# LSTM products of periods 1 and 2 on unsplit fp32 operands, with another order of loads and of work

### What does this kernel compute?

```python
x = x + _L0_gnn_ref(_layernorm(x), adj, ...)      # x: 32 x 256 x 128, adj: 256 x 256
x = x + _L0_ffn_ref(_layernorm(x), ...)

# _L0_gnn_ref
h = relu(einsum('ts,bsh->bth', adj, x @ Wg0 + bg0))
h = relu(einsum('ts,bsh->bth', adj, h @ Wg1 + bg1))
for p in range(1, 5):                              # windows of p tokens
    nw = T // p
    wins = h[:, :nw * p, :].reshape(B * nw, p, 128)
    last = lstm_last(Wih[p-1], Whh[p-1], bih[p-1], bhh[p-1], wins)   # gates i, f, g, o
    h[:, arange(nw) * p + (p - 1), :] = last
# _L0_ffn_ref: one of 32 experts for each token
idx = argmax(xf @ router_w.T + router_b)
out = relu(relu(xf @ W1[idx] + b1[idx]) @ W2[idx] + b2[idx])
```

### What does the change do?

Streams 0 to 5 (periods 1 and 2) multiply the raw fp32 weights by unsplit fp32 states, one fp32 matmul in place of three fp32r passes; that is 34 products on 256 columns. The high and low parts of `hin`, `hp` and of the first hidden state of period 2 are no longer made; `hb`'s even tokens are split once, high on ScalarE and low on GpSimd. `lw_raw` has memory of its own (`x2T` and `xn2` now lie on `x_t` and `h1`), and the splits of the weights of periods 1 and 2 go. The expert weights are loaded in two parts, between those of the LSTM. The first warming matmuls go from 11 to 4, and 14 short ones on zeros are put between the first units; the orders of all four engines are new.

```diff
+def is_split(k, i):
+
+    return k == REST or (k >= PAIR0 and i == 1)
...
-        "warm t0 wc t1 bb t2 t3 w0 w1 w3 y0 y3 y1 w2 z3 z1 y2 a1 z0 a3 X10 a0 X30 z2 X00 a2 X20 X40 X50 Et0 X41 H41 X51 "
-        "Ex0 H51 El0 Ew01 Ew00 X60 Eo0 X61 Et1 Eb00 Eb01 H61 Eb02 Ex1 X62 El1 H62 Eb03 Eo1 Eq00 Eq01 Eb10 X63 Et2 Eb11 "
-        "X64 H64 Eq02 Ex2 Eq03 X65 H65 El2 Eb12 Eb13 X66 H66 Eo2 Eq10 Eq11 Eb20 Eq12 Et3 Eb21 Eq13 Eb22 Eb23 Ex3 Eq20 "
-        "Eq21 El3 Eq22 Ew30 Eq23 Eo3 Ew31 Eb30 Eb31 Eb32 Eb33 Eq30 Eq31 Eq32 Eq33",
+        "warm fi26 bb wc fi26 fi26 fi26 t0 fi26 fi26 fi26 t1 w0 t2 w1 t3 y0 w2 y1 w3 z0 z1 y2 y3 a0 a1 z3 X00 a3 X10 z2 "
+        "X30 a2 X20 X40 X50 Et0 X41 H41 X51 Ex0 H51 Ew01 El0 Ew00 X60 Eo0 X61 Et1 Eb00 Eb01 H61 Eb02 Ex1 X62 El1 H62 Eq00 "
+        "Eb03 Eo1 Eq01 Eq02 Eb10 Eq03 X63 Et2 Eb11 X64 H64 Eb12 Ex2 X65 El2 H65 Eq10 Eb13 X66 H66 Eo2 Eq11 Eq12 Eb20 Eb21 "
+        "Et3 Eq13 Eb22 Eq20 Eq21 Ex3 Eb23 El3 Eq22 Ew31 Ew30 Eo3 Eq23 Eb30 Eb31 Eb32 Eb33 Eq30 Eq31 Eq32 Eq33",
...
-        "ls0 ls1 ls3 eb0 w0 w1 w3 ls2 lw0 eb1 eb2 eb3 eb4 w2 z1 z3 lw1 lw2 b1 z0 a1 lw5 lw3 a3 lw4 lw6 C10 a0 C30 z2 K10 "
-        "K30 C00 a2 L10 K00 L30 L00 C20 K20 L20 C40 Es0 K40 C50 L40 En0 K50 C41 L50 Ex0 K41 L41 Ep0 C51 Eg0 Ec0 Er0 K51 "
-        "L51 Eh0 C60 K60 Es1 L60 Em00 En1 C61 Ex1 K61 Ep1 L61 Eg1 Ec1 Em01 Er1 Eh1 C62 Em02 K62 L62 Em03 Em10 C63 Es2 K63 "
-        "L63 Em11 En2 C64 K64 L64 Ex2 Ef0 Ep2 C65 K65 Eg2 Em12 Ec2 L65 Er2 Eh2 Em13 C66 K66 L66 Es3 Em20 Em21 En3 Ef1 "
-        "Em22 Ex3 Em23 Ep3 Eg3 Ec3 Er3 Eh3 Ef2 Em30 Em31 Em32 Em33 Ef3",
+        "ls0 ls1 w0 w1 ls2 eb0 ls3 eb1 w2 eb2 eb3 w3 z1 z0 z3 C00 z2 C10 lw3 C30 K10 K00 K30 C20 eb4 K20 C40 Es0 C50 K40 "
...
+        lw_raw = sb("lw_raw", [P, 7, 4 * P])
...
-        lw_raw = gact[:, :, :, :].rearrange("p u q n -> p (u q n)")[:, 0:len(LSTM_WEIGHTS) * 4 * P].rearrange("p (j g) -> p j g", g=4 * P)
...
-        hin_hi, hin_lo = hi_lo("hin", [P, GB, T])
+        hin = sb("hin", [P, GB, T])
...
-        hp_hi, hp_lo = hi_lo("hp", [P, GB, 2, T // 2])
+        hp = sb("hp", [P, GB, 2, T // 2])
...
-        N_WARM = 11
+        N_WARM = 4
...
+                if p == 1:
+                    sp.dma_start(ew_raw[:, 0:W2_AT], expert_w_d[:, 0:W2_AT]).then_inc(ew_loaded[0], 16)
+                elif p == 2:
+                    sp.dma_start(ew_raw[:, W2_AT:R_AT + E], expert_w_d[:, W2_AT:R_AT + E]).then_inc(ew_loaded[1], 16)
+                    sp.dma_start(xT[:, :], xT_d).then_inc(xT_loaded, 16)
...
+                whole = s == 0
+                if p <= 2:
+                    pe.wait_ge(lw_loaded[p - 1], 16)
+                    if p == 1:
+                        pe.wait_ge(gnn_hi[k], 3)
+                        pe.wait_ge(gnn_lo[k], 2)
+                        r = hin[:, k, :]
+                    else:
+                        if whole:
+                            for b in range(batches(k).start, batches(k).stop):
+                                pe.wait_ge(hf_ready[b], 1)
+                        r = hp[:, batches(k), s, :]
+                    for q in products_of(k, s):
+                        gate_is_free(k, i, q)
+                        o = gate_ps(k, i, q)
+                        mm = nc.tensor.matmul(o if p == 1 else o.rearrange("p (b w) -> p b w", b=PAIR), lw_raw[:, w, q * P:q * P + P], r,
+                                              start=whole or gate_place(k, q)[1] == 0, stop=whole)
+                        if whole:
+                            mm.then_inc(gate_ready[k], 1)
+                    return
...
+                if p == 2:
+                    pe.wait_ge(lw_loaded[1], 16)
+                    pe.wait_ge(hf_ready[k], i)
+                    for q in products_of(k, s):
+                        nc.tensor.matmul(gate_ps(k, i, q), lw_raw[:, w, q * P:q * P + P], hf[:, u // 2, 0:N],
+                                         start=False, stop=q in (O_, G_)).then_inc(gate_ready[k], 1)
+                    return
...
+                    for b in range(GB):
+                        act.wait_ge(hf_ready[b], 1)
+                    hi_of(hb_hi[:, 0::2, :], even_of_p1()).then_inc(even_made[0], 1)
...
-                        for j in range(raw_weights_under(int(name[1]))):
-                            act.wait_ge(lw_lo_made[j], 1)
...
-                    dve.wait_ge(gnn_hi[b], 3)
-                    relu_lo_of(hin_lo[:, b, :], bank[2 * b + 1][:, 0:T], hin_hi[:, b, :]).then_inc(gnn_lo[b], 1)
...
-                if (k, i) not in HI_ON_SCALAR:
+                if k < PAIR0:
+                    nc.vector.tensor_tensor(whole, shaped(o), shaped(c), ALU.mult).then_inc(hf_ready[k], 1)
+                    return
+                if is_split(k, i) and (k, i) not in HI_ON_SCALAR:
```

More of the change, by code:

```diff
@@ L61, with splits_until @@
 HI_ON_SCALAR = []
+def is_split(k, i):
+    return k == REST or (k >= PAIR0 and i == 1)
+def splits_until(k, i):
+    return sum(is_split(k, n) for n in range(i + 1))
 def batches(k):
@@ L161 @@
     "PE":
[4 rows of a table removed]
[4 rows of a table added]
     "ACT":
[3 rows of a table removed]
[3 rows of a table added]
     "DVE":
[5 rows of a table removed]
[5 rows of a table added]
     "Pool":
-        "const lp0 mask lp1 gbias lp3 lp2 e11 e13 e10 e12 ev0 ev1 p0 ew0 e20 e30 e23 e21 e22 e31 ew1 ew2 p1 e4 ew3 p2 p3",
+        "const lp0 lp1 lp2 lp3 gbias ew2 ew0 mask ew1 e11 e13 e10 e20 e12 ew3 p0 ev1 e30 e23 e21 e22 e31 p1 e4 p2 p3",
 }
@@ L238, in gnn_lstm_moe @@
         yz, h1 = sb("yz", [P, GB, T]), sb("h1", [P, GB, T])
-        hin_hi, hin_lo = hi_lo("hin", [P, GB, T])
+        hin = sb("hin", [P, GB, T])
         hb_hi, hb_lo = hi_lo("hb", [P, T, GB])
-        hp_hi, hp_lo = hi_lo("hp", [P, GB, 2, T // 2])
+        hp = sb("hp", [P, GB, 2, T // 2])
         hs_hi, hs_lo = hi_lo("hs", [P, 2, WIDEST])
         gact = sb("gact", [P, 4, 4, WIDEST])
-        lw_raw = gact[:, :, :, :].rearrange("p u q n -> p (u q n)")[:, 0:len(LSTM_WEIGHTS) * 4 * P].rearrange("p (j g) -> p j g", g=4 * P)
         cell, tc = sb("cell", [P, 4, WIDEST]), sb("tc", [P, 4, WIDEST])
         ig, fc, hf = (sb(name, [P, 2, WIDEST]) for name in ("ig", "fc", "hf"))
-        h_of_p1 = sb("h_of_p1", [P, GB, T])
         h_of_p2 = sb("h_of_p2", [P, 2, HALF // 2])
@@ L252, in gnn_lstm_moe @@
         h_of_p4 = sb("h_of_p4", [P, T // 4 * GB])
-        x2T = sb("x2T", [P, TOK])
+        x2T = x_t[:, :, :].rearrange("p b t -> p (b t)")
         st2 = sb("st2", [P, TILES, 6])
@@ L258, in gnn_lstm_moe @@
         rs2 = sb("rs2", [P, TILES])
-        xn2 = sb("xn2", [P, TILES, P])
+        xn2 = h1[:, :, :].rearrange("p b (j d) -> p (b j) d", d=P)
         xn2T_hi, xn2T_lo = hi_lo("xn2T", [P, TOK])
@@ L279, in gnn_lstm_moe @@
         lw_loaded = sems("lw_loaded", 4)
-        ew_loaded, eb_loaded, xT_loaded = sem("ew_loaded"), sem("eb_loaded"), sem("xT_loaded")
+        ew_loaded, eb_loaded, xT_loaded = sems("ew_loaded", 2), sem("eb_loaded"), sem("xT_loaded")
         const_made = sem("const_made")
         wc_ready, wc_made, bias_ready, bias_made = (sem(n) for n in ("wc_ready", "wc_made", "bias_ready", "bias_made"))
-        lw_hi_made, lw_lo_made = sem("lw_hi_made"), sems("lw_lo_made", len(LSTM_WEIGHTS))
+        lw_hi_made, lw_lo_made = sems("lw_hi_made", len(LSTM_WEIGHTS)), sems("lw_lo_made", len(LSTM_WEIGHTS))
         ew_hi_made, ew_lo_made = sem("ew_hi_made"), sems("ew_lo_made", 4)
@@ L320, in as_tokens, with even_of_p1 @@
             return flat.rearrange("p (t b) -> p t b", b=GB)
+        def even_of_p1():
+            return hp[:, :, 0, :].rearrange("p b w -> p w b")
         def is_last(k, i):
@@ L328, in h_final @@
             p, _ = STREAMS[k][i]
-            if p <= 2:
-                return h_of_p1[:, k, :] if p == 1 else h_of_p2[:, k - PAIR0, :]
+            if p == 2:
+                return h_of_p2[:, k - PAIR0, :]
             return [h_of_p3, h_of_p4][p - 3][:, :]
@@ L336, in h_of_step @@
             if k < PAIR0:
-                return h_final(k, i), lambda v: as_tokens(v, k), hp_hi[:, k, :, :], hp_lo[:, k, :, :]
+                return hp[:, k, :, :], lambda v: as_tokens(v, k), None, None
             if is_last(k, i):
@@ L382, in _ @@
                 sp.dma_start(lw_raw[:, j, :], lw_v[:, j, :]).then_inc(lw_loaded[p - 1], 16)
-            sp.dma_start(xT[:, :], xT_d).then_inc(xT_loaded, 16)
-            sp.dma_start(ew_raw[:, :], expert_w_d).then_inc(ew_loaded, 16)
+                if p == 1:
[3 more added lines that the diff above has]
+                    sp.dma_start(xT[:, :], xT_d).then_inc(xT_loaded, 16)
             for k in range(NBLOCK):
@@ L420, in weight_lo @@
             def weight_lo(j):
-                pool.wait_ge(lw_hi_made, j + 1)
+                pool.wait_ge(lw_hi_made[j], 1)
                 nc.gpsimd.tensor_tensor(lw_lo[:, j, :], lw_raw[:, j, :], lw_hi[:, j, :].bitcast(F32),
@@ L429, in expert_lo @@
                 c = slice(n * PIECE, n * PIECE + PIECE)
-                if n == 0:
+                if n == 2:
```

(63 more changed lines are left out.)

### Where does the old version spend its time?

One profiled execution on the slowest core, in us unless ns is written; L12 is line 12 of the kernel. 1 busy time (PEld: TensorE's weight loads), 2 busy tenths in 40 slices (PEclk: granted clock), 3 DMA queues, 4 the chain that ended last, 5 costly groups with the idle time before them and its releaser, 6 DMA issues.

```text
span 93.2 us, 1816 instructions; the slowest of 8 cores (91.9 to 93.2 us)
## 1 busy us (share of the span) xinstructions
PE 83.6 (90%) x599; PEld 73.6 (79%) x599; DVE 68.9 (74%) x190; ACT 51.1 (55%) x122; POOL 27.1 (29%) x61
## 2 busy tenths in 40 slices
PE   4989699999687899858999999999999999999980
PEld 1347578999467798757989898999999999998970
DVE  0305788999976999982988999887679769772830
ACT  4106349999689475909477395736362834405600
POOL 6665250000316990964730006530000003000000
PEclk9999999999999999999999999999999999999999
DMA  1797998930000000000000000000010000101001
GB/s 43 121 248 133 287 281 303 369 125 0 4 4 0 4 0 0 7 0 0 0 0 0 0 0 0 7 0 0 8 51 7 0 0 0 56 0 63 0 0 56
DMA packets 2715, 5.07 MB, mean 54 GB/s; under 512 B 433, under 2 KB 1810, under 8 KB 2578
## 3 DMA queue, kind: packets, MB, share of 16 engines
q1 hardware_dynamic: 2704, 4.96, 18.5%
q10 hardware_dynamic: 2, 0.00, 0.0%
HBM read 4.43 MB, written 0.52 MB: 53 GB/s over the span
## 4 chain that ended last, share of the span: by engine, by line
PE 66%; DVE 15%; DMA 5%; issue 5%; SPq 4%; ACT 2%; DVEq 0%
PE bank L523 12%; PE bank L524 11%; PE bank L525 11%; PE bank L541 7%; DMA eb_raw<-in_expert_b 5%; PE bank L738 5%; PE bank L666 3%; PE bank L661 3%; PE bank L662 3%; PE bank L672 2%; DVE hs_hi L1001 2%; PE bank L640 2%; PE bank L648 2%; SPq L372 2%; ACT gact L845 2%
## 5 line engine op out<-in xcount | busy, mean ns | idle before, releaser
L845 ACT ACTIVATE gact<-bank,gbias 128x256 f32<-128x256 f32 (+1 forms) x52 | 21.5, 490 | 13.2 <-PE bank L666 9.6
L443 POOL TENSOR_TENSOR x2T<-h_of_p,xT 128x64 f32<-128x64 f32 (+6 forms) x18 | 7.3, 427 | 26.2 <-DVE h_of_p L1002 26.2
L871 ACT ACTIVATE hm_hi<-bank 128x512 fp32r<-128x512 f32 x16 | 9.3, 595 | 5.9 <-PE bank L525 4.6
L902 DVE SCALAR_TENSOR_TENSOR hm_lo<-bank,hm_hi 128x512 fp32r<-128x512 f32 x16 | 10.7, 683 | 1.8 <-ACT hm_hi L871 1.8
L523 PE MATMUL bank<-xn2T_hi,ew_hi 128*128 128x256 f32 x32 | 11.2, 350 | 0.0
L523 PE MATMUL bank<-hm_hi,ew_hi 128*128 128x256 f32 x32 | 9.4, 295 | 0.0
L524 PE MATMUL bank<-xn2T_hi,ew_lo 128*128 128x256 f32 x32 | 9.0, 282 | 0.0
L525 PE MATMUL bank<-xn2T_lo,ew_hi 128*128 128x256 f32 x32 | 9.0, 281 | 0.0
L524 PE MATMUL bank<-hm_hi,ew_lo 128*128 128x256 f32 x32 | 8.9, 279 | 0.0
L525 PE MATMUL bank<-hm_lo,ew_hi 128*128 128x256 f32 x32 | 8.9, 279 | 0.0
L541 PE MATMUL bank<-adj_raw,yz 128*128 128x256 f32 x32 | 8.1, 387 | 0.9 <-DVE yz L963 0.9
(11 more groups left out here) (139 smaller groups left out, 243.2 us busy)
## 6 DMA issues: line engine op xcount, KB each, us to landing
gact<-in_lstm_w SPq DMA_DIRECT2D x3, 512.0 KB, 7.8
ew_raw<-in_expert_w SPq DMA_DIRECT2D x1, 1040.0 KB, 12.3
x_nat<-in_x_nat SPq DMA_DIRECT2D x4, 128.0 KB, 4.2
xT<-in_xT SPq DMA_DIRECT2D x1, 512.0 KB, 11.1
out_x<-x_nat SPq DMA_DIRECT2D x4, 128.0 KB, 1.8
adj_raw<-in_adjT SPq DMA_DIRECT2D x1, 256.0 KB, 4.7
gact<-in_lstm_w SPq DMA_DIRECT2D x1, 256.0 KB, 5.3
gw_raw<-in_gnn_w SPq DMA_DIRECT2D x2, 64.0 KB, 3.3
```

The costliest lines, as they stand in the source:

```text
L443: nc.gpsimd.tensor_tensor(view(x2T[:, at:at + n]), h, view(xT[:, at:at + n]), ALU.add)\
L845: nc.scalar.activation(gact[:, BUFFER[k], q, 0:N], gate_ps(k, i, q), ACT.Tanh if q == G_ else ACT.Sigmoid, bias=gbias[:, b:b + 1]).then_in ...
L871: nc.scalar.activation(hm_hi[i % NHM][:, :], mid_bank(k, j)[:, :], ACT.Relu).then_inc(hm_hi_ready, 1)
L902: return nc.vector.scalar_tensor_tensor(out=dst, in0=src, scalar=0.0, in1=hi.bitcast(F32), op0=ALU.max, op1=ALU.subtract)
```

### How long did it take before?

| what | before |
|---|---|
| median of 3 runs | 94.67 us |
| the profiled execution: its time, and the span of its slowest core | 94.95 us, 93.2 us |
| spans of the 8 cores | 91.9 to 93.2 us |
| TensorE matmul busy | 83.6 us (90%), 599 records |
| VectorE, ScalarE, GpSimd busy | 68.9, 51.1, 27.1 us |
| TensorE busy in 10 to 12, 24 to 32, 38 to 42.7 us | with gaps; nearly full elsewhere up to 90 us |
| granted TensorE clock | full in every stretch |
| loads | 5.07 MB, nearly all landed by about 20 us |

### Did it help?

New time over old: 1.0092, so slower.

The changed kernel took 95.47 us (median of 4 runs, 95.27 to 95.70) against 94.58 us (4 runs) of the kernel before: ratio 1.0092, 95% interval 1.0064 to 1.0120, so 0.9 us slower. The profiled execution took 95.70 us, its slowest core 93.9 us.

A forecast was written before the change was run, and what follows sets the result against it. TensorE and VectorE were taken to bound the kernel in turn up to about 41 us, then TensorE alone; -1.4 + 2.9 - 2.4 = -0.9 us gave 93.8 us, range 92.2 to 95.6 us.

The forecast's parts named there:

- The start: Ahead of the first adjacency product: two graph units put before VectorE's bias split bring that product 1.4 us earlier.
- 34 fp32 products: Streams 0 to 5: 0.435 us each against 0.35 for three passes, 2.9 us more, all on the path.
- VectorE's relief: TensorE's gaps before stream 6: VectorE loses near 9 us of 31, so 2.4 us of gaps go.
- The stage behind stream 6: From stream 6 to the end of the kernel: time unchanged.
- The route to the slower side: Gaps are latency, early start half lost: -0.7 + 2.9 - 1.0 = +1.2 us, 95.9 us; slower chance 0.26.

### Why was the prediction wrong?

The forecast was 93.8 us, 0.9 faster; the kernel took 95.47, 0.9 us slower. The main cause of the measured slowdown is the new start of TensorE: with 4 long warming matmuls in place of 11, and short matmuls and fp32 products between them, TensorE stays at the lower of its two clock levels until 8 to 11 us in place of 5 to 8. Put alone into the kernel before, this start made it 1.3 us slower (96.04 against 94.73 us, ratio 1.0128, interval 1.0072 to 1.0185). Undone alone in the changed kernel (11 long ones, no short ones), it brought the median core (of the eight of a profiled execution) from a span of 93.3 us to 91.9, and the profiled execution from 95.70 to 94.08 us. The median of ten such executions stayed at 95.66 us, since in eight of them single cores ran long, behind the lost clock at 42 us or with no cause found: this undoing shows the cause in the marks of the trace, not in the median time.

The sum had three terms, and took the rest of the kernel as unchanged:

- **The start, forecast 1.4 us earlier: this is the step that failed.** It was argued from a wait of VectorE for the expert biases' load, behind which TensorE waited 0.90 us for its first product with the adjacency matrix. The new order of VectorE did take this wait away. But TensorE's own work ahead of that product was priced at nothing, though the same diff cut the warming matmuls. On the median core the product came 0.80 us later (9.81 to 10.61 us). The Trainium skill says of this, in "TensorE: Matmul & The Clock Gate", section "What's actually happening", that "the default state is throttled, and activity releases the throttle"; the distances between starts agree (0.21 us for a record of 128 fp32 columns until 10.8 us on one core, 0.11 behind it). With the 11 long matmuls back it came at 9.08 on the median core, 0.73 earlier than before the change, and on the latest of the eight cores at 9.51 in place of 10.91, the forecast 1.4 us. At the first product of the LSTM, ahead of which both orders have the same work, 0.79 us of this were left on the median core (16.57 against 17.36) and 1.2 on the latest (17.00 against 18.17). So the wait was read rightly, on two cores that came late before; the clock, which the forecast left out, cost 1.5 us on the median core, more than the end of the wait gave there.
- **34 fp32 products, forecast 2.9 us dearer and all of it on the path, and VectorE's relief, forecast to take 2.4 us of gaps away: their sum came nearly out, by luck.** From the first LSTM product to stream 6 the median core needed 23.39 us in place of 22.61, 0.78 us more where the sum said 0.5. The price of a product was right, 0.435 us (three in 1.31 us). Its place on the path was not: when each product was replaced by three cheap passes on zeros, 3.6 us of TensorE's work went and only 0.68 us of time; the rest came back as waits. And the relief by itself gave nothing: that kernel, with the relieved VectorE and products even cheaper than before the change, needed 22.71 us for the stretch against 22.61. The dearer products mostly fill time in which TensorE would have waited. What sets the pace there, the latency of gates, cell and tanh or the orders of the engines, was not told apart. The gaps were also read too large: TensorE's idle time from 24 to 43 us before was 4.0 us, not 5, and between the two marks it fell only from 3.8 to 3.1 us.
- **The stage behind stream 6, forecast unchanged:** it took 0.52 us less (52.38 to 51.86 us). The orders differ there, and a wait of 0.3 us for a gate's activation is gone; which of the moves gives the rest was not tried.

The route to the slower side that the forecast named had two halves. Its first, that the gaps are latency and not VectorE's load, is nearer to what the kernel with the cheap passes shows; but then the 2.9 us are not on the path either, and the stretch came out 1.1 us shorter than this route had it (0.78 us more against 1.9). Its second, an early start half lost to the loads of the later batches, did not happen: the start was lost to the clock. That the time of 95.47 us lies near this route's 95.9 is luck.

Without the new start the change may be a small gain: the median core's span is 91.9 us in place of 92.4, and the two executions in which no core ran long took 94.08 and 93.94 us against 94.7. It is not shown as a gain of the kernel, since in the other eight, 95.27 to 97.46 us, some core ran 1.5 to 3.5 us longer.

### What carries over to other kernels?

Matmuls that only warm TensorE are part of the time budget of what comes behind them: a change that trades them for lighter work has to be priced at both clock levels, and the distance between starts in the first microseconds tells which level holds, also where the granted clock reads 1.00. An engine that is 100% busy in a stretch may be busy at half pace. Before a term of the sum is read from the slowest core, look whether its wait exists on the other seven. And where two terms cancel, as 2.9 and 2.4 us did here, a sum that comes out proves neither: hold one of them fixed and measure the other.

### What did the runs show of the hardware?

Here the clock was lost behind a single short pause: in two kernels (4 long warming matmuls alone; cheap passes in place of the fp32 products) cores ran at 0.50 to 0.61 of the clock for 2 to 4 us behind a pause of 1.45 us at 40 to 42 us, which followed a stretch with other pauses of 0.3 to 1.3 us. It cost some 1.1 to 1.2 us from stream 6 to the end (53.0 against 51.85 us). Twelve matmuls on zeros in that pause kept every core of 20 executions of two kernels at 0.995 or more. The changed kernel has the same pause and did not lose the clock in its 4 executions; why not is open.

A second delay is open too. With 11 long warming matmuls in the changed kernel single cores needed 93.7 to 95.4 us at a granted clock of 1.000, the pause filled or not.

VectorE's operations on two fp32 operands were stretched beside GpSimd. The timeline of the kernel after shows a state that takes 1.73 us while GpSimd works from 33.78 to 35.30 us, and the next operation of the same shape 0.43 us:

```profile
...
33.78 1.52 POOL L465 TENSOR_TENSOR hb_lo<-hp,hb_hi 128x512 fp32r<-128x512 f32 x1 [0.61 <-ACT hb_hi L804]
33.85 1.73 DVE L1017 TENSOR_TENSOR hf<-gact,tc 128x256 f32<-128x256 f32 x1
...
35.60 0.43 DVE L996 TENSOR_TENSOR ig<-gact 128x256 f32<-128x256 f32 x1
...
```

The Trainium skill has the rule in "SBUF — State Buffer", section "SBUF: two separate sides": the two engines share one pair of ports, which a VectorE instruction with two inputs in SBUF or a GpSimd instruction that reads SBUF, whichever starts first, holds to its end. The trace agrees in the instructions looked at: this one starts 0.07 us behind GpSimd's and ends 0.28 behind it; a split of weights of 0.68 us took 1.75 us from 23.68 on beside GpSimd's 23.47 to 24.88. In the kernel before the high part of the hidden state took 0.94 and 1.07 us beside GpSimd, 0.42 us elsewhere. So the forecast's 1005 ns for each of them was mostly stretch, and taking this instruction away moved the stretch to the next one. The chain of waits of the changed kernel runs through it (1.65 us from 33.93 on), so a part of what VectorE's relief should have given may have gone there. No run took it away.
